# The first scan tiles: decay ahead of the copy of B's rows on ScalarE, drives 4 and 5 one tile later on VectorE

**Profiler page.** The page is one execution under the profiler, slowest core; times in us unless marked ns, Lnnn a source line. Parts: engine busy times, 40 slices in busy tenths (PEclk is TensorE's granted clock), DMA queues, the critical chain, the costliest instruction groups (busy, mean ns, idle before and its releaser), DMA issues.

```text
span 5148.3 us, 70454 instructions
## 1 busy us (share of the span) xinstructions
PE 4343.1 (84%) x20739; PEld 1932.9 (38%) x20739; DVE 3924.9 (76%) x6749; ACT 2201.1 (43%) x2939; POOL 2323.7 (45%) x1526
## 2 busy tenths in 40 slices
PE   6878998788978888788987889879898788988986
PEld 2316342263413534144341633316333163422633
DVE  6797768877598776977669776797767977688774
ACT  1452355424454244532545325452354423554243
POOL 1593117831286312952139522494116931178312
PEclk8879898798978899788997889879898788987998
DMA  6350424414243222423134231441414404244042
GB/s 210 132 179 36 77 70 155 166 40 77 72 159 138 65 52 96 168 105 79 39 120 172 77 79 44 143 168 51 91 64 139 172 36 75 70 154 170 30 87 70
DMA packets 189136, 531.26 MB, mean 103 GB/s; under 512 B 23772, under 2 KB 68160, under 8 KB 181248
## 3 DMA queue, kind: packets, MB, share of 16 engines
q1 hardware_dynamic: 180312, 502.16, 31.9%
q0 software_dynamic: 8368, 23.73, 1.4%
HBM read 457.92 MB, written 67.11 MB: 102 GB/s over the span
## 4 chain that ended last, share of the span: by engine, by line
PE 43%; DVE 22%; issue 18%; POOL 8%; ACT 4%; DVEq 3%; DMA 1%; SPq 1%; POOLq 0%; ACTq 0%
POOL buf_scan L819 6%; DVE part_max L2032 5%; PE ps L1449 5%; DVE buf_scan L1903 5%; PE ps L1540 5%; PE ps L1261 4%; PE ps L1481 3%; PE ps L1522 3%; PE ps L1387 3%; PE ps L1213 2%; PE ps L1407 2%; DVE buf_du L1927 2%; PE ps L1235 2%; PE ps L1326 2%; PE ps L1281 2%
## 5 line engine op out<-in xcount | busy, mean ns | idle before, releaser
L819 POOL TENSOR_TENSOR buf_scan<-buf_scan,buf_decay 128x1024 f32<-128x1024 f32 x512 | 1195.3, 2355 | 153.4 <-DVE buf_scan L1903 153.4
L2032 DVE TENSOR_REDUCE part_max<-ps 128x1 f32<-128x512 f32 (+3 forms) x1216 | 730.0, 656 | 193.9 <-PE ps L1484 119.7
L1026 ACT ACTIVATE ps<-buf_delta,neg_a 128x1024 f32<-128x1024 f32 x512 | 572.5, 1118 | 679.6 <-DVE buf_scan L1903 676.1
L1117 ACT ACTIVATE buf_decay<-ps 128x1024 f32<-128x1024 f32 (+2 forms) x640 | 593.8, 938 | 593.8 <-PE ps L1522 591.0
L1301 PE MATMUL ps<-buf_scan,ident 64*64 64x512 f32 x4096 | 761.1, 827 | 36.0 <-POOL buf_scan L819 35.0
L864 POOL TENSOR_SCALAR_AFFINE_SELECT buf_decay<-buf_decay 128x256 f32<-128x256 f32 (+1 forms) x384 | 190.0, 498 | 1139.1 <-ACT buf_decay L1117 1137.8
L1291 PE MATMUL ps<-w_v,pick_state 96*128 96x512 bf16 x1024 | 419.6, 502 | 322.8 <-DVE xT L1884 170.7
L1903 DVE TENSOR_TENSOR_SCAN buf_scan<-ps,xT 128x1024 f32<-128x1024 f32 x256 | 581.2, 2280 | 25.1 <-ACT ps L1026 25.1
L1903 DVE TENSOR_TENSOR_SCAN buf_scan<-ps,xn 128x1024 f32<-128x1024 f32 x256 | 581.8, 2280 | 16.6 <-ACT ps L1026 16.2
L1291 PEld LDWEIGHTS ps<-w_v,pick_state 96*128 96x128 bf16 x1024 | 68.8, 105 | 920.0 <-DVE xn L1884 370.1
L1540 PE MATMUL ps<-buf_decay,buf_du 128*32 128x512 f32 (+3 forms) x3072 | 327.8, 499 | 11.2 <-POOL buf_decay L864 10.7
(11 more groups left out here) (264 smaller groups left out, 7322.2 us busy)
## 6 DMA issues: line engine op xcount, KB each, us to landing
buf_decay<-c_rows_dram SPq DMA_DIRECT2D x512, 512.0 KB, 3.9
buf_u<-qk_parts SPq DMA_DIRECT2D x192, 128.0 KB, 5.2
buf_decay<-sorted_h_dram SPq DMA_DIRECT2D x27, 640.0 KB, 5.8
sorted_out_dram<-buf_scan SPq DMA_DIRECT2D x27, 640.0 KB, 3.3
w_stream<-in_w_moe SPq DMA_DIRECT2D x8, 2048.0 KB, 10.0
w_stream<-w_sorted SPq DMA_DIRECT2D x8, 2048.0 KB, 7.7
buf_y<-in_c_trig SPq DMA_DIRECT2D x8, 2048.0 KB, 9.0
buf_delta<-w_sorted SPq DMA_DIRECT2D x9, 1792.0 KB, 8.8
```

The source lines that it names most:

```text
L819: nc.gpsimd.tensor_tensor(scan[:, k % RING, :], scan[:, k % RING, :], c_rows[:, k % RING, :], ALU.mult).then_inc(read_out.sem, 1)
L1026: nc.scalar.activation(decay[decay_slot(k)], delta[:, c, :], ACT.Exp, scale=neg_a[:, n, c:c + 1]).then_inc(decay_ready.sem, 1)
L1117: nc.scalar.activation(probs_view(n % PROBS, cols, heads), heads_view(2 + 2 * (n % SLOTS), cols, heads), ACT.Exp, scale=float(DH) ** -0.5) ...
L2032: nc.vector.tensor_reduce(part_max[:, i, s0 // HALF, heads[0]:heads[-1] + 1], raw_view(bank, cols, heads), AX_X, ALU.max)\
```

**Starting point.**

- time, median of 3 runs: 5153.04 us (5147.19 to 5156.94)
- the profiled execution: time, span: 5150.18 us, 5148.3 us
- TensorE, weight loads: 4343.1 us (84%), 1932.9 us (38%)
- VectorE: 3924.9 us (76%)
- ScalarE: 2201.1 us (43%)
- GpSimd: 2323.7 us (45%)
- scans (L1903), 512: 2280 ns each
- VectorE's drives (L1884), 416: about 1.2 us each
- decays (L1026), 512: 1118 ns each

**Reference program.**

```python
delta = softplus(u @ dt_w.T + dt_b);  A = -exp(A_log)
Bt, Ct = u @ Bp_w.T + Bp_b, u @ Cp_w.T + Cp_b
def step(h, inp):
    d_, b_, c_, u_ = inp
    dA = exp(d_[..., None] * A)
    h = dA * h + (d_ * u_)[..., None] * b_[:, None, :]
    y = einsum('ben,bn->be', h, c_)
    return (h, y)
```

**Modification.** In ScalarE's program of tiles 0 to 10 the decay of tile k+2 now comes ahead of the copy for tile k+3 (if there is one) and of `keep_step`; `keep_step(3)` moves to the end of tile 10 from the beginning of tile 11. From tile 11 on the order is as before. In VectorE's program drives 4 and 5 move from tiles 2 and 3 to tiles 3 and 4, ahead of scans 3 and 4.

```diff
                 for k, (c, n) in enumerate(SCAN_TILES):
+                    if k + LEAD < SINGLE:
+                        decay_of(k + LEAD)
+                    if k + LEAD + 1 < TILES_IN_SCAN and BY_POOL[k + LEAD + 1]:
+                        copy_b(k + LEAD + 1)
                     if k == SINGLE // 2 - 1:
                         keep_step(2)
-                    if k + LEAD == SINGLE:
+                    if k + LEAD + 1 == SINGLE:
                         keep_step(3)
-                    if k + LEAD + 1 < TILES_IN_SCAN and BY_POOL[k + LEAD + 1]:
-                        copy_b(k + LEAD + 1)
-                    if k + LEAD < TILES_IN_SCAN:
+                    if SINGLE <= k + LEAD < TILES_IN_SCAN:
                         decay_of(k + LEAD)
...
                     if k == 2:
                         make_drive(2)
-                    if k > 1 and k + LEAD < TILES_IN_SCAN and not BY_POOL[k + LEAD]:
+                    if k in (3, 4):
+                        make_drive(k + 1)
+                    if k > 4 and k + LEAD < TILES_IN_SCAN and not BY_POOL[k + LEAD]:
                         make_drive(k + LEAD)
```

**Outcome.**

| | before | after |
|---|---|---|
| time, median (nine runs each) | 5151.23 us (5142.27 to 5156.94) | 5166.81 us (5161.94 to 5170.1) |
| the profiled execution: time, span | 5150.18 us, 5148.3 us | 5167.91 us, 5166.2 us |

What follows compares the result with a forecast made beforehand. VectorE was taken to bound the scan once decays have two buffers, with no slack in the first thirteen tiles. Eight sequences times 2.7 us, 21.6 us, gave 5175 us; some clock loss made it 5177 us, between 5164 and 5194.

Steps and rivals of the forecast that it cites:

- The head's gain is lost in front of drive 7: Tiles 2 to 4: scans start about 4 us earlier, but drive 7 waits for unmoved selection matmuls, so scan 5 starts unchanged.
- the other way: Head: TensorE's rows come earlier, the 4 us last eight times, giving 5121 us; faster by over 0.2% had chance 0.07.
- The copy for tile 9 slips 2.7 us behind decay 8: ScalarE: copy starts near 829.3 us, 2.7 us later; tile 10's rows, drive 10 and scan 8 move equally; 21.6 us over eight sequences.
- The late keeping stops TensorE for some 3 us: Chunk 2's delta slips behind decay 7, stopping TensorE some 3 us; its clock may fall, costing another 1 or 2 us.
- No later wait absorbs the loss: Later scan, decays with two buffers: VectorE is busy 49.95 of 50 us, so the 2.7 us per sequence stays lost.
- the sum's last one: Whole kernel: eight sequences times 2.7 us, 21.6 us, carried straight into the time: 5175 us, or 5177 us with some clock loss.

**Why the prediction was right.**

The time went up, as forecast, to 5166.8 us, 13 to 22 us above the kernel before by the interval, where 24 us (5153 to 5177 us) had been forecast: the way and the mechanism held, the size came out at some two thirds. The main cause is ScalarE's order in tiles 5 and 6. Two things that TensorE waits for, the copy of B's rows for tile 9 and keeping chunk 2's delta, slipped behind decays 8 and 7, which must wait for scans 7 and 6. Either one holds TensorE's rows for tile 10, and with them drive 10 and scan 8. With the keeping alone put back the kernel took 5192.6 us, with the copy alone put back 5163.3 us, and with both put back 5145.4 us, beside 5148.3 us for the kernel before, a recorded ratio of 0.9999 (0.9989 to 1.0009).

- *The head's gain is lost in front of drive 7.* It was: scans 2 to 4 start 3 to 4 us earlier, yet VectorE then idles 3.31 us ahead of drive 7, and scan 5 starts 23.3 us after scan 0 (23.6 before). With drives 7 and 8 also moved one tile later, and ScalarE's late steps undone, scan 5 started at 20.0 us: the order on VectorE did hold it. (That kernel took 5142.2 us, a ratio to before of 0.9992, 0.9983 to 1.0002, so no gain in time is shown.) TensorE's rows for drive 7 came at 21.5 us (21.9 before), so the other way, on which they come earlier and the 4 us last, was not taken.
- *The copy for tile 9 slips 2.7 us behind decay 8, and scan 8 with it, eight times: 21.6 us.* Scan 8 starts 21.6 us later in sum. That this agrees to the digit is luck: scan 5 starts 1.4 us earlier in sum, so from scan 5 to scan 8 it is 23.0 us, and the late keeping had a part in them. In the second sequence the copy slipped 2.7 us, counted from scan 5 (10.64 us after it, 7.95 before). The copy's input was there at 828.72 us and it ran at 835.25 us: decay 7, the keeping and decay 8 among others stood ahead of it in ScalarE's program. The Trainium skill (PSUM — Partial Sum Buffer, "Engine vs sequencer instructions") states that ScalarE's queue is strict FIFO; by that the ready copy must wait, and the trace agrees with these two numbers.
- *The late keeping stops TensorE for some 3 us; its clock may fall; 1 or 2 us more.* The stop took 3.27 us, the projection behind it 3.48 us instead of 1.99, at a granted clock of 0.56. In sum scan 9 is 22.8 us late, 1.2 us more than scan 8: in the first, fourth and seventh sequence the rows for tile 10 also ran at the lower clock (1.06 us instead of 0.60), and scan 9 followed scan 8 after 4.06 us instead of 3.62. What the prediction had not seen is that this was not an addition to the late copy but a second cause of the same size beside it: with the copy put back the scan stages were still 21.2 us longer than before.
- *No later wait absorbs the loss.* Scan 63 is 22.9 us late in sum, scan 9 22.8 us.
- The step that came out smaller is the sum's last one, from the scan stages to the whole: 22.9 us in the scan stages, near the 24 forecast, became 17.9 us in the profiled span and 15.6 us between the medians. The 5.0 us between the first two lie outside the scans. That rest of the span differs by up to 12.8 us among the six traces of this case, one execution each, so an effect of the change on it is not shown, and why the medians differ by less than the scan stages stays open.

**What to carry to other kernels.**

When two steps on one in-order engine change places, ask of each what it waits for: an independent step (the copy, whose input was long there) that goes behind one that waits for the loop's own chain (decay 8, which needs scan 7) inherits that wait, and so does everything it releases. A gain at the head of a pipeline lasts only to the next step whose time another engine sets; here one early drive in the program took 3.3 us back. And undo suspects together as well as one by one: of two delays that run side by side either one, undone alone, leaves the loss, so that each looks innocent until both are undone.

**What the runs showed that was not expected.**

Putting one of the two late steps back made the kernel slower, not faster: 5192.6 us against 5166.8. With chunk 2's delta kept early TensorE's projection was done by 838.2 us, and the engine then idled 4.65 us until the copy; the granted clock was 1.00 in the 8 us that end with the wait and 0.51 behind it, for 6.5 us in which it was busy 6.13 us. The projection in that stretch took 3.78 us instead of 1.99, and scan 9 came 6.1 us after scan 8 instead of 3.6. In the changed kernel TensorE fell to the lower clock too, behind 3.27 us without work, but the work that it slowed was the late projection (0.56 from 833.0 to 836.5 us), which ran while the copy was still to come. The rows for tile 10 followed it without a pause. In five of the eight sequences they took about 0.60 us, in the second sequence with a clock of 1.00 from 836.5 us on; in the other three they took 1.06 us, and scan 9 came 0.4 us later behind scan 8. The Trainium skill (TensorE: Matmul & The Clock Gate, "HAM oscillation — how this bites in real kernels") tells of work that starts at the lower clock behind every wait that lets the engine fall back; the windows of this run agree, with 0.51 behind the 4.65 us.
